# Moving expert weight loads across a stage boundary and forming the sort's one-hot tables tile by tile

## The diff under test

Four W2 loads are issued at the start of stage one, ahead of the small parameter loads; the other four and the two of W1 go to a SyncE stream of stage two. The wait for the x1 stores moves from SyncE's end of stage one to VectorE, ahead of the first write to the tables. The tables are formed per tile of 128 tokens by three `tensor_scalar` instructions each, with a scalar per partition (`bf`, `af`) and a bf16 iota; `OA` has two planes in place of three, and the default index of an empty slot comes from counting down. The tiles' experts `EX` are computed by GpSimd, and ScalarE copies `PT`.

```diff
+                for e in range(SOON):            # SOON = 4
+                    load_w2(sp, e)
                 at = 0
                 for part in params:
...
-                    if t >= RX:
-                        load_w2(t - RX)
-                for e in range(NQD - RX, E):
-                    load_w2(e)
-                for e in range(LATE, E):
-                    sp.dma_start(W1s[:, :, e * F:(e + 1) * F], w1_v[e]).then_inc(w1_in, 16)
-                for k in range(RX):
-                    sp.wait_ge(x1_out[k], 16 * (NQD // RX))
...
+            @block.sync                          # stage two
+            def _(sp):
+                for e in range(SOON, E):
+                    load_w2(sp, e)
+                for e in range(LATE, E):
+                    sp.dma_start(W1s[:, :, e * F:(e + 1) * F], w1_v[e]).then_inc(w1_in, 16)
...
-                pe.wait_ge(oa_ready, 3)
                 for t in range(NT):
-                    if t % OBT == 0:
-                        pe.wait_ge(ob_ready, t // OBT + 1)
+                    pe.wait_ge(tables_ready, t + 1)
                     mm = pe.matmul(slp[:, :], OB[:, t, :], OA[:, t, :], start=t == 0, stop=t == NT - 1)
...
-                dve.tensor_tensor(OA[:, :, 0:NS], over(af[:, :], [P, NT, NS], 2), over(iota[:, 0:NS], [P, NT, NS], 1),
-                                  ALU.is_equal).then_inc(oa_ready, 1)
-                dve.wait_ge(oa_ready, 1)
-                dve.tensor_scalar(OA[:, :, NS:2 * NS], OA[:, :, 0:NS], part[:, 0:1], None, ALU.mult)\
-                   .then_inc(oa_ready, 1)
-                dve.tensor_tensor(OA[:, :, 2 * NS:3 * NS], OA[:, :, 0:NS], over(iota[:, 0:NT], [P, NT, NS], 2),
-                                  ALU.mult).then_inc(oa_ready, 1)
-                for t in range(0, NT, OBT):
-                    dve.tensor_tensor(OB[:, t:t + OBT, :], over(bf[:, t:t + OBT], [P, OBT, P], 2),
-                                      over(iota[:, :], [P, OBT, P], 1), ALU.is_equal).then_inc(ob_ready, 1)
-                then(dve.tensor_tensor(exc ...))  # EX, PT: five instructions on VectorE
...
+                for k in range(RX):
+                    dve.wait_ge(x1_out[k], 16 * (NQD // RX))
+                for t in range(NT):
+                    dve.tensor_scalar(OB[:, t, :], iotab[:, :], bf[:, t:t + 1], None, ALU.is_equal)
+                    dve.tensor_scalar(OA[:, t, 0:NS], iotab[:, 0:NS], af[:, t:t + 1], part[:, 0:1], ALU.is_equal,
+                                      ALU.mult)
+                    last = dve.tensor_scalar(OA[:, t, NS:2 * NS], iotab[:, 0:NS], af[:, t:t + 1], float(NT - 1 - t),
+                                             ALU.is_equal, ALU.mult)
+                    last.then_inc(tables_ready, 1)
                 dve.wait_ge(sl_ready, 1)
-                then(dve.tensor_copy(sl[:, :], slp[:, :]))
-                then(dve.scalar_tensor_tensor(out=tok ...))  # and three more
+                then(dve.tensor_scalar(tok[:, :], slp[:, 0:NS], -1.0, float(NTOK), ALU.mult, ALU.add))
+                then(dve.scalar_tensor_tensor(out=IDX[:, :], in0=slp[:, NS:2 * NS], scalar=-float(P), in1=tok[:, :],
+                                              op0=ALU.mult, op1=ALU.add))
...
+            @block.gpsimd                        # EX: seven instructions, the first and largest:
+            def _(pool):
+                pool.wait_ge(tend_set, 1)
+                pool.tensor_tensor(exd[:, :, :], over(iota[:, 0:NS], [P, NS, E - 1], 2),
+                                   over(tend[:, 0:E - 1], [P, NS, E - 1], 1), ALU.subtract).then_inc(ex_step, 1)
...
+            @block.scalar
+            def _(act):
+                act.wait_ge(par_t, 1)
+                act.activation(PT[:, :, :].rearrange("p k e -> p (k e)"), ptp[:, :], ACT.Copy)
```

More of the change, by code:

```diff
@@ L1069, in route, with load_w2 @@
         made = sem("made")
+        x1_out = [sem(f"x1_out{k}") for k in range(RX)]
+        SOON = 4
+        def load_w2(sp, e):
+            sp.dma_start(W2s[:, e, :].rearrange("p (c d) -> p c d", c=FC), w2_v[e]).then_inc(w2_in, 16)
         with ExitStack() as c2:
@@ L1087, in route @@
             x1_ready = sem2("x1_ready")
-            x1_out = [sem2(f"x1_out{k}") for k in range(RX)]
             x1v = x1_rows.rearrange("(i p) d -> p i d", p=P)
@@ L1095, in _ @@
             def _(sp):
-                def load_w2(e):
-                    sp.dma_start(W2s[:, e, :].rearrange("p (c d) -> p c d", c=FC), w2_v[e]).then_inc(w2_in, 16)
+                for e in range(SOON):
+                    load_w2(sp, e)
                 at = 0
@@ L1187, in route @@
             iota = sb3("iota", [P, P])
+            iotab = sb3("iotab", [P, P], BF16)
             part = sb3("part", [P, 1])
@@ L1206, in route @@
             OB = LT[:, 0:NT * P // 2].bitcast(BF16).rearrange("p (t q) -> p t q", t=NT)
-            OA = LT[:, NT * P // 2:NT * (P + 3 * NS + 1) // 2].bitcast(BF16)[:, 0:NT * 3 * NS]\
+            OA = LT[:, NT * P // 2:NT * (P + 2 * NS) // 2].bitcast(BF16)\
                 .rearrange("p (t q) -> p t q", t=NT)
-            sl = sb3("sl", [P, 3 * NS])
             tok = sb3("tok", [P, NS])
-            gap = sb3("gap", [P, NS])
+            exd = sb3("exd", [P, NS, E - 1])
             exc = sb3("exc", [P, NS, E - 1])
-            exf = sb3("exf", [P, NS])
+            exs = sb3("exs", [P, NS, 3])
+            exf = [sb3(f"exf{k}", [P, NS]) for k in range(3)]
             pfx = ps3("pfx", [P, E * NT])
             tot = ps3("tot", [P, E * NT])
-            slp = ps3("slp", [P, 3 * NS])
+            slp = ps3("slp", [P, 2 * NS])
             ptp = ps3("ptp", [P, NPAR * E])
@@ L1221, in route @@
             counts = sem3("counts")
-            oa_ready = sem3("oa_ready")
-            ob_ready = sem3("ob_ready")
-            OBT = 8
+            tend_set = sem3("tend_set")
+            ex_step = sem3("ex_step")
+            tables_ready = sem3("tables_ready")
             sl_ready = sem3("sl_ready")
             block = c3.enter_context(nc.Block())
+            @block.sync
[4 more added lines that the diff above has]
+                    sp.dma_start(W1s[:, :, e * F:(e + 1) * F], w1_v[e]).then_inc(w1_in, 16)
             @block.tensor
@@ L1261, in _ @@
                 dve.tensor_copy(iota[:, :], ints[:, :]).then_inc(rt, 1)
-                dve.tensor_copy(part[:, :], intp[:, :]).then_inc(rt, 1)
-                n[0] = 3
+                dve.tensor_scalar(part[:, :], intp[:, :], -1.0, float(P), ALU.mult, ALU.add).then_inc(rt, 1)
+                dve.tensor_copy(iotab[:, :], ints[:, :]).then_inc(rt, 1)
+                n[0] = 4
                 dve.wait_ge(rt, n[0])
@@ L1285, in _ @@
                 then(dve.tensor_reduce(tiles[:, :], full[:, :, :], AX, ALU.add))
-                then(dve.tensor_tensor_scan(tend[:, :], ones[:, 0:E], tiles[:, :], 0.0, ALU.mult, ALU.add))
+                dve.tensor_tensor_scan(tend[:, :], ones[:, 0:E], tiles[:, :], 0.0, ALU.mult, ALU.add).then_inc(tend_set, 1)
+                dve.wait_ge(tend_set, 1)
                 then(dve.tensor_tensor(tbeg[:, :], tend[:, :], tiles[:, :], ALU.subtract))
@@ L1308, in _ @@
-                for t in range(0, NT, OBT):
-                    dve.tensor_tensor(OB[:, t:t + OBT, :], over(bf[:, t:t + OBT], [P, OBT, P], 2),
-                                      over(iota[:, :], [P, OBT, P], 1), ALU.is_equal).then_inc(ob_ready, 1)
-                then(dve.tensor_tensor(exc[:, :, :], over(iota[:, 0:NS], [P, NS, E - 1], 2),
-                                       over(tend[:, 0:E - 1], [P, NS, E - 1], 1), ALU.is_ge))
-                then(dve.tensor_reduce(exf[:, :], exc[:, :, :], AX, ALU.add))
@@ L1315, in _ @@
-                then(dve.tensor_copy(EX[:, :], exf[:, :]))
-                dve.wait_ge(par_t, 1)
-                then(dve.tensor_copy(PT[:, :, :].rearrange("p k e -> p (k e)"), ptp[:, :]))
-                dve.wait_ge(sl_ready, 1)
-                then(dve.tensor_copy(sl[:, :], slp[:, :]))
-                then(dve.scalar_tensor_tensor(out=tok[:, :], in0=sl[:, 2 * NS:3 * NS], scalar=float(P),
-                                              in1=sl[:, NS:2 * NS], op0=ALU.mult, op1=ALU.add))
-                then(dve.tensor_scalar(gap[:, :], sl[:, 0:NS], -float(NTOK), float(NTOK), ALU.mult, ALU.add))
@@ L1324, in _ @@
-                then(dve.tensor_tensor(exf[:, :], tok[:, :], gap[:, :], ALU.add))
-                then(dve.tensor_copy(IDX[:, :], exf[:, :]))
+                for k in range(RX):
[7 more added lines that the diff above has]
+                    last.then_inc(tables_ready, 1)
@@ new lines, in _, with over @@
+                dve.wait_ge(sl_ready, 1)
+                then(dve.tensor_scalar(tok[:, :], slp[:, 0:NS], -1.0, float(NTOK), ALU.mult, ALU.add))
[3 more added lines that the diff above has]
+            def _(pool):
+                def over(ap, shape, axis):
+                    return ap.unsqueeze(axis).broadcast_to(shape)
+                pool.wait_ge(tend_set, 1)
```

(13 more changed lines are left out.)

## The program it belongs to

```python
x = x + _layernorm(attention(_layernorm(x)))          # 4096 rows of 256: "x1"
logits = _layernorm(x) @ centroids.T                  # 8 experts
assign = jnp.argmax(logits, axis=-1)
# per token, with its expert's weights W1 (256x1024), W2 (1024x256):
h = relu(layernorm_affine(xn) @ W1[assign] + b1[assign])
y = xn + h @ W2[assign] + b2[assign]
x = x + _layernorm(y)
```

## The kernel as it stood

| | |
|---|---|
| median time of three runs | 928.69 us (928.61 to 935.27) |
| profiled execution | 930.73 us, span 929.0 us |
| TensorE, VectorE, ScalarE busy over the span | 89%, 72%, 59% |
| transfers from 541 to 553 us | 6 GB/s |
| transfers from 553 to 577 us (projection, x1) | 277 GB/s |
| granted clock from 577 to 596, from 630 us on | 0.52, 0.98 |
| first up-projection of an expert on TensorE | 629.06 us |

### Its profile

The page is one execution under the profiler, slowest core; times in us unless marked ns, Lnnn a source line. Parts: engine busy times, 40 slices in busy tenths (PEclk is TensorE's granted clock), DMA queues, the critical chain, the costliest instruction groups (busy, mean ns, idle before and its releaser), DMA issues. The chain is left out here.

```text
span 929.0 us, 20325 instructions
## 1 busy us (share of the span) xinstructions
PE 830.6 (89%) x5520; PEld 495.3 (53%) x5521; DVE 664.5 (72%) x2212; ACT 544.7 (59%) x1205; POOL 285.6 (31%) x540
## 2 busy tenths in 40 slices
PE   7999999999999999999999866118999999999993
PEld 3532343333433334333333255018999999999993
DVE  7789888988898888988897046265666666666652
ACT  3625666766677776777677734015655666556661
POOL 4402423234233342333333210031444334343211
PEclk8968999999999999999999979558999999999997
DMA  5102222231211111111220019920110100000000
GB/s 193 48 30 77 82 87 97 93 106 40 87 60 48 55 44 44 60 49 55 83 71 20 32 47 309 366 82 21 33 34 29 35 30 32 31 30 25 17 24 1
DMA packets 55508, 62.88 MB, mean 68 GB/s; under 512 B 12910, under 2 KB 47110, under 8 KB 55312
## 3 DMA queue, kind: packets, MB, share of 16 engines
q1 hardware_dynamic: 51696, 53.67, 17.6%
q0 software_dynamic: 3744, 8.40, 2.9%
HBM read 35.86 MB, written 9.55 MB: 49 GB/s over the span
## 5 line engine op out<-in xcount | busy, mean ns | idle before, releaser
L762 ACT ACTIVATE PR<-bank 128x512 f32<-128x512 f32 (+1 forms) x512 | 257.3, 572 | 128.5 <-PE bank L676 126.1
L810 DVE CUSTOM_DVE_ANT_0 junk<-bank,causal 128x384 bf16<-128x384 f32 (+3 forms) x512 | 220.8, 486 | 32.6 <-PE bank L645 31.4
L645 PE MATMUL bank<-K,Q 96*128 96x512 bf16 (+3 forms) x768 | 223.5, 337 | 8.6 <-DVE R L782 5.9
L676 PE MATMUL bank<-Q,K 99*128 99x512 bf16 (+3 forms) x768 | 226.2, 332 | 4.6 <-ACT W1s L762 2.7
L813 DVE TENSOR_REDUCE MP<-bank 128x1 f32<-128x512 f32 x256 | 162.5, 680 | 15.0 <-PE bank L645 14.9
L943 POOL TENSOR_SCALAR_AFFINE_SELECT PR<-PR 128x512 f32<-128x512 f32 x96 | 61.2, 637 | 297.4 <-ACT PR L762 295.2
L1484 PE MATMUL hp<-XNT,LT 128*128 128x128 f32 x1248 | 147.4, 277 | 2.7 <-DVE XNT L1556 2.7
L1484 PEld LDWEIGHTS hp<-XNT,LT 128*128 128x128 f32 x1248 | 146.8, 194 | 5.3 <-DVE XNT L1556 3.4
L676 PEld LDWEIGHTS bank<-Q,K 99*128 99x128 bf16 x768 | 68.2, 98 | 145.6 <-ACT PR L762 63.0
L1492 PE MATMUL yp<-W2s,LT 128*128 x624 | 141.2, 379 | 0.7 <-DVE z L1568 0.7
L693 PE MATMUL bank<-PR,V 128*32 128x512 f32 (+2 forms) x1152 | 129.5, 534 | 0.2 <-ACT W1s L748 0.2
(11 more groups left out here) (187 smaller groups left out, 788.7 us busy)
## 6 DMA issues: line engine op xcount, KB each, us to landing
Q<-T SPq DMA_DIRECT2D x192, 64.0 KB, 2.6
W1s<-in_L_ffn_W_dram SPq DMA_DIRECT2D x8, 1024.0 KB, 5.5
W2s<-in_L_ffn_W_dram SPq DMA_DIRECT2D x8, 1024.0 KB, 10.7
Y<-in_L_attn_x_dram SPq DMA_DIRECT2D x8, 512.0 KB, 7.4
Y<-W1s SPq DMA_DIRECT2D x32, 128.0 KB
LT<-in_L_attn_x_dram SPq DMA_DIRECT2D x8, 512.0 KB, 5.1
x_rows<-LT SPq DMA_DIRECT2D x8, 512.0 KB, 3.8
W1s<-den_rows SPq DMA_DIRECT2D x15, 256.0 KB
```

What stands on the lines that cost most here:

```text
L645: last = pe.matmul(bank[:, at:at + w], Q[0:NR, g, i // BW, h, i % BW * P:(i % BW + 1) * P], K[b % 2][0:NR, k * NQ:k * NQ + w], start=True, ...
L676: last = pe.matmul(dst[:, i, :], K[b % 2][0:KR, j * P:(j + 1) * P], Q[0:KR, g, c, h, off:NQ], start=True, stop=True)
L762: act.activation(PR[t % RB][:, heads[0]:heads[-1] + 1, off:NQ], unit_of(ST[(NU * n + u) % STB], s), ACT.Exp, scale=SCALE).then_inc(exp_don ...
L810: op = dve.tensor_tensor_reduce(junk[:, done % 2, at:at + w], src, causal[:, NQ - w:NQ], 1.0, LOWEST, ALU.add, ALU.max, dst)
```

## Expected

The prediction took SyncE's queue alone to set the pace at the end of stage one. From 928.7 us it subtracted 18.0 for the stall and 0 for the tables, about 910.7, and predicted 911 us, 905 to 917 in 8 of 10 cases.

## Measured

The edit saved 1.2% of the run time.

| | before | changed |
|---|---|---|
| median time | 929.96 us (928.38 to 935.27, 10 runs) | 918.25 us (915.13 to 924.85, 10 runs) |
| span of the profiled execution | 929.0 us | 916.8 us |

The ratio is 0.9878, with a 95% interval of 0.9849 to 0.9907: the change gains 1.2% (0.9 to 1.5%), about 11 us. The direction was right; the time lies 1.25 us above the top of the predicted range, 905 to 917 us.

The account below looks back on a forecast made before the run.

Parts of the forecast that it names:

- The stall: End of stage one: VectorE idles 19.25 us for SyncE's queue; the sort then starts near 578.35, 18.0 us gained.
- The early loads: Four W2 loads before the x1 stores: 4 MB at 360 GB/s, about 12 us, through when the first store comes.
- The late loads: Six remaining loads beside the sort: 6.3 MB, 17.5 us, ending at about 598, near the sort's own end.
- The tables: Inside the sort: 96 small VectorE instructions at 0.10 us each, 9.6 us, replace the 10.5 us from first table to indices.
- a draw: New tables and tail against the old 10.5 us stretch: no net change, 2 us either way.
- The 0.9 us that it put behind the last table: End of the sort's table stretch: 0.9 us for the last matmul and the shorter tail.
- its worst case: Early loads delay x1 stores and reloads some 8 us, tables at 0.2 us per instruction cost 10 more: about 929 us.
- the sum: Whole kernel: 928.7 - 18.0 + 0 = about 910.7 us.
- The head of the sort: Sort before the first table: covered only by the claim that inside the sort little changes.

## Afterwards

### Why the direction was right and the time too low

**The main cause.** The gain comes from taking the weight loads, and the wait for the x1 stores, off the end of stage one: with these moved and the old tables kept, the kernel took 910.43 us against 929.66 (ratio 0.9786, 0.9756 to 0.9815), 19.2 us less. The time came out above the forecast because the new tables cost time: with them alone and the loads left where they were, it took 935.53 us against 929.66 (ratio 1.0064, 1.0045 to 1.0083), 5.9 us more. Both together gave 918.25 us, 7.8 us above the kernel with the loads moved alone. So the tables took back between 31 and 41% of the gain.

**The stall: right.** The prediction said that the sort waits for nothing but SyncE's queue of issues, since a stage ends on all engines together, and that 18.0 us would go. The idle time ahead of the sort fell from 19.25 to 0.73 us, 18.5 us, in the changed kernel and with the loads alone. No run moved the loads and left the wait for the stores where it was. In the changed kernel the last store was issued at 576.08 us and took 3.4 us to land, and the sort began at 576.88; a stage that still waited for that store would by this estimate have ended some 3 us later.

**The early loads: later than forecast, without harm.** They were to run through a nearly idle stretch at 360 GB/s and be through when the first x1 store came. From 541 to 553 us it moved 303 GB/s, 3.6 MB of their 4.2, so they were not through when that store was issued at 551.93, and the first reload of a buffer was issued 6.2 us behind it, not 3.2. The x1 stage was not held up even so: the last logits ended at 576.15 us in the changed kernel, 577.07 before.

**The late loads: right.** They run beside the sort (349 GB/s from 577 to 596 us) and are as good as done 8 us before it ends. By the prediction's own figures they end at 578.35 + 17.5 = 595.9 us, not at the 598 that it names.

**The tables: the step that failed.** The prediction put 0.10 us on each of the 96 small table instructions, 9.6 us, and called the exchange a draw. They came 0.167 us apart, 16.0 us in all (587.43 to about 603.5), and from the first table to the end of the indices 6.44 us were lost. The 0.9 us that it put behind the last table held. The price stood below the one row that it named, two casts of 128 and 1 elements that start 0.14 us apart, and neither of them has a scalar per partition, that is an operand with one value for each partition, such as `bf[:, t:t + 1]`. The new instructions have one, two and one, and take 0.17, 0.20 and 0.14 us to the next start. With constants in all four places, and besides that only another comparison in two of the three, a tile took 0.26 in place of 0.50 us: 0.06 us per scalar. With only the second scalar of the middle instruction replaced, and nothing else, that one fell from 0.20 to 0.14 us, and the stretch by 1.95 us, 0.061 us per scalar. By that price 128 scalars make 7.8 us, and the stretch with constants throughout was 16.95 - 9.24 = 7.71 us shorter. Without them the instructions cost 0.11, 0.08 and 0.07 us, about the predicted price. The Trainium skill's Vector Engine (DVE) Microarchitecture Reference, "Measured stream behaviour on trn2", gives about 75 ns per instruction after queue overlap, on top of a cost per column measured on 4-byte elements. The narrow instructions with constants start 0.07 to 0.08 us apart, all 39 columns included, which is near that fixed part alone; those with scalars, at 0.14 to 0.20 us, take about twice as much and more.

The prediction did name 0.2 us per instruction, but only in its worst case, together with stores that are held up; its draw left the tables 2 us either way. Another 1.3 us of the miss is no step of the working: the sum starts from 928.7 us, the median of three runs, and that of ten is 929.96.

The trace of before held a nearer row. Its `tensor_scalar` with a mean and a reciprocal root per partition (256 f32 elements) was followed by the next start 0.33 us later:

```profile
636.04 0.41 DVE L1600 TENSOR_SCALAR Y<-Y,mvf,rsf 128x256 f32<-128x256 f32 x1
636.37 0.41 DVE L1600 TENSOR_SCALAR XNf<-Y,mvf,rsf 128x256 f32<-128x256 f32 x1
```

That row alone does not separate width from scalars, but it has the same kind of operands.

**A smaller miss.** The head of the sort was taken as unchanged and took 0.74 us more. About 0.14 of it is the additional bf16 iota. The rest lies in four instructions that ran beside GpSimd's work on the tiles' experts (583.88 to 587.75 us): 0.42 to 0.79, 0.61 to 0.70, 0.18 to 0.28 and 0.18 to 0.23 us. With the loads moved and that work left on VectorE, behind the tables, they took 0.42, 0.61, 0.18 and 0.18 us again, with the transfers just as busy. No run moved GpSimd's work alone, so that it is the cause is likely and not shown. The Trainium skill's SBUF — State Buffer, "Who interferes with whom", says that a VectorE instruction with two SBUF inputs contends with a GpSimd instruction that reads SBUF. The instruction that nearly doubled has two SBUF inputs; the trace agrees with its 0.37 us.

**What ruled out other causes.** The interval of 0.50 us per tile is the same at 588 us, with the transfers at 349 GB/s, as at 603, with them nearly idle, and GpSimd's work ends at 587.75, during the second table instruction. VectorE had no idle time before any of the 96, so it waited for no other engine. Neither transfers nor GpSimd nor TensorE set the interval. The price is the same at both widths: from 0.17 to 0.11 us with 128 elements, from 0.14 to 0.07 with 39. Why a scalar per partition costs 0.06 us, the runs do not show; they show the price.

### What to carry to other kernels

Price a small VectorE instruction by a row with the same operands, not only the same size: here each scalar per partition cost 0.06 us, nearly as much as the rest of a 39-element instruction (0.07 to 0.08), and 32 tiles of four such scalars took 7.7 us, where 19.2 were gained elsewhere. Where a stage boundary waits for a queue of issues that nothing in the stage needs, move them into the neighbouring stages, and the wait for its stores to where their buffers are written again; the two were worth 18.5 us. When a change has two parts, time each alone: one of these was a gain of 19 us and the other a loss of 6.

### What the runs showed that was not expected

Widening a table instruction with one scalar from 39 to 128 bf16 elements cost only 0.03 us (0.14 to 0.17 us between starts, the narrow one with a second operation), half of what one scalar cost.

The busy time of such instructions overstates what they take. The costliest groups of VectorE in the changed kernel from 575 to 606 us (count, busy us, mean ns, idle):

```profile
L1309 DVE TENSOR_SCALAR LT<-iotab,af,part 128x39 bf16<-128x39 bf16 x32 | 10.1, 316 | 0.0
L1308 DVE TENSOR_SCALAR LT<-iotab,bf 128x128 bf16<-128x128 bf16 x32 | 8.7, 271 | 0.0
L1311 DVE TENSOR_SCALAR LT<-iotab,af 128x39 bf16<-128x39 bf16 x32 | 8.2, 255 | 0.0
```

They add up to 27.0 us in a stretch of 16.0, so on average 1.7 of them overlap, and the records grow from 0.23 to 0.28 us for the third while the starts keep their 0.50 us. What an instruction costs in such a row is the distance to the next start.
